# Front of a batch over two half turns, and attention sums divided out of PSUM, in the last stage of a graph network

## The diff under test

A sixth role g is put into the turns: the front's batch norm, residual add and statistics of batch i+3 run in steps 5 to 7 of a turn, and its layer norm scale, transposes and linear product (f) in steps 0 to 5 of the next. The maxima of a batch go to steps 0 to 3, two a step, and the linear product from step 6 to step 4, the transposes of s2 from step 7 to step 5. The copy of the attention sums out of PSUM is gone: VectorE takes the reciprocals from the denominators in PSUM after the maxima of step 3, and ScalarE divides the eight tiles from PSUM into SBUF right after. The residual add of GpSimd moves to step 0 of the next turn. There is one turn more at the start (13 in place of 12), and the fifth turn is taken out of the loop. In the long parts of the diff the lines taken out, which stand above, are left out.

```diff
@@ -1278,7 +1278,7 @@
         TOP, LOW, SHF = (sb(l3, n, [P, NT]) for n in ("TOP", "LOW", "SHF"))
         NV = 8
         V = [sb(l3, f"v{k}", [P, T]) for k in range(NV)]
-        ATT = sb(l3, "ATT", [P, NT, D + 1])
+        ATT = sb(l3, "ATT", [P, NT, D])
         REC = sb(l3, "REC", [P, NT])
         XR = sb(l3, "XR", [P, NT, D])
         XO = sb(l3, "XO", [P, NT, D])
@@ -1299,8 +1299,8 @@
         m_ok = Signal("m_ok", NT)
         e_ok = Signal("e_ok", NT)
         att_pe = Signal("att_pe", NT, credit=NV)
-        att_ok = Signal("att_ok", 2, credit=2)
-        rec_ok, scaled_ok = Signal("rec_ok", 1), Signal("scaled_ok", 2)
+        att_ok = Signal("att_ok", 1, credit=1)
+        rec_ok = Signal("rec_ok", 2)
         sum_ok = Signal("sum_ok", 1, credit=1)
         res_ok = Signal("res_ok", 2)
         front_norm, back_norm = Norm("front", 1, 0), Norm("back", 1, 1)
@@ -1322,17 +1322,17 @@
 
             return column.broadcast_to([P, P])
 
-        def turns(eng, step, n=NT, last=B - 2):
-
-            def turn(i, stages="cmfko"):
-                for q in range(n):
+        def turns(eng, step):
+
+            def turn(i, stages="cmfgko"):
+                for q in range(NT):
                     step(q, *((i, plus, 1) if name in stages else None
-                              for name, plus in (("c", 0), ("m", 1), ("f", 2), ("k", -1), ("o", -2))))
-            for i, stages in ((-2, "f"), (-1, "mf"), (0, "cmf"), (1, "cmfk")):
+                              for name, plus in (("c", 0), ("m", 1), ("f", 2), ("g", 3), ("k", -1), ("o", -2))))
+            for i, stages in ((-3, "g"), (-2, "fg"), (-1, "mfg"), (0, "cmfg"), (1, "cmfgk")):
                 turn(i, stages)
-            with eng.Fori(2, last) as i:
+            with eng.Fori(2, B - 3) as i:
                 turn(i)
-            for i, stages in ((B - 2, "cmko"), (B - 1, "cko"), (B, "ko"), (B + 1, "o")):
+            for i, stages in ((B - 3, "cmfko"), (B - 2, "cmko"), (B - 1, "cko"), (B, "ko"), (B + 1, "o")):
                 turn(i, stages)
 
         with nc.Block() as block:
@@ -1360,58 +1360,69 @@
                     settle(act)
                     nc.scalar.activation(V[j % NV][:, :], V[j % NV][:, :], ACT.Exp, bias=SC[:, index(b), 1, j:j + 1]).then_inc(e_ok.sem, 1)
 
...
+                def features(f, h):
+                    x3t_pe.reach(act, f, h + 1)
+                    nc.scalar.activation(F3[:, h * HALF:(h + 1) * HALF], PS[:, PF, :], ACT.Copy).then_inc(f_ok.sem, 1)
+
+                def slopes(m, h):
+                    d_pe.reach(act, m, h + 1)
+                    settle(act)
+                    nc.scalar.activation(DB[:, index(m), h * HALF:(h + 1) * HALF], PS[:, PF, :], ACT.Copy, scale=ALPHA - 1.0).then_inc(d_ok.sem, 1)
+
+                def normal(g):
+                    if later(g, 0):
+                        zt_pe.reach(act, ahead(g, -1), 2)
+                    settle(act)
+                    nc.scalar.activation(Z3[:, :], HW[:, index(g), 0:T], ACT.Identity, bias=bnp[:, 2, 4:5], scale=bnp[:, 2, 3:4]).then_inc(z_ok.sem, 1)
+
+                def linear(f, m):
+                    wh_pe.reach(act, f, 1)
+                    settle(act)
+                    for b0, b1, n in PARTS:
+                        t0, t1 = 3 * b0, 3 * b0 + n * (b1 - b0)
+                        nc.scalar.activation(HW[:, index(f), t0 * (D + 2):t1 * (D + 2)].rearrange("p (b n) -> p b n", b=b1 - b0),
+                                             PS[:, PS2 + b0:PS2 + b1, 0:n * (D + 2)], ACT.Copy).then_inc(wh_ok.sem, 1)
+                    wh_ok.reach(act, f, 2)
+                    if m:
+                        small.reach(act, m, 6)
+                        d_pe.reach(act, m, 2)
+                    settle(act)
+                    nc.scalar.activation(S12[:, :, :], tiles_of(f)[:, :, D:D + 2].rearrange("p t s -> p s t"), ACT.Copy).then_inc(s12_ok.sem, 1)
+
+                def divided(k):
+                    rec_ok.reach(act, k, 2)
+                    sum_ok.reach(act, ahead(k, -1), 1)
+                    settle(act)
+                    for t in range(NT):
+                        ins = nc.scalar.activation(ATT[:, t, :], att(t)[:, 0:D], ACT.Copy, scale=REC[:, t:t + 1])
+                    ins.then_inc(att_ok.sem, 1)
+
+                def step(q, c, m, f, g, k, o):
+                    if f and q == 2:
+                        features(f, 1)
+                    if m and q == 3:
+                        slopes(m, 1)
+                    if f and q == 5:
+                        linear(f, m)
                     if q < 2 and k:
                         exps(k, NT - 2 + q)
                     if q >= 2 and c:
                         exps(c, q - 2)
...
+                    if f and q in (0, 1):
+                        front_norm.act_scale(act, f, 1, X3, X3, x3_ok.sem, q)
+                    if f and q == 1:
+                        features(f, 0)
+                    if m and q == 2:
+                        slopes(m, 0)
+                    if k and q == 3:
+                        divided(k)
+                    if g and q == 5:
+                        normal(g)
+                    if o and q in (6, 7):
+                        if q == 6 and later(o, 0):
                             out_ok.reach(act, ahead(o, -1), 1)
                             settle(act)
...
+                        back_norm.act_scale(act, o, 1, XR, XO, res_ok.sem, q - 6)
 
                 act.sem_inc(att_ok.sem, att_ok.credit)
                 turns(act, step)
@@ -1439,27 +1450,28 @@
                     nc.gpsimd.tensor_copy(SC[:, index(m)], SCN[:, :, :]).then_inc(sc_ok.sem, 1)
                     nc.gpsimd.tensor_tensor(SHF[:, :], TOP[:, :], LOW[:, :], ALU.subtract).then_inc(small.sem, 1)
                     small.reach(pool, m, 7)
...
+                    nc.gpsimd.tensor_copy(tiles_of(m)[:, :, D:D + 1], ones2[:, :, :]).then_inc(ones_ok.sem, 1)
+
+                def residual(o):
+                    xa_ok.reach(pool, o, 1)
+                    att_ok.reach(pool, o, 1)
+                    if later(o, 0):
+                        res_ok.reach(pool, ahead(o, -1), 2)
                     settle(pool)
...
+                    nc.gpsimd.tensor_tensor(XR[:, :, :], XA[:, index(o)], ATT[:, :, :], ALU.add).then_inc(sum_ok.sem, 1)
+
+                def step(q, c, m, f, g, k, o):
+                    if f and q == 0:
                         front_norm.pool_rstd(pool, f, 1, shifts=True)
...
+                    if m and q == 4:
                         rows(m)
                     if c:
                         v_ok.reach(pool, c, q + 1)
                         nc.gpsimd.tensor_tensor(V[q % NV][:, :], V[q % NV][:, :], PENT[:, q, :], ALU.add).then_inc(m_ok.sem, 1)
...
+                    if o and q == 0:
+                        residual(o)
+                    if o and q == 5:
                         back_norm.pool_rstd(pool, o, 1, shifts=True)
...
                 nc.gpsimd.memset(ones2[:, :, :], 1.0).then_inc(ones2_ok, 1)
                 pool.wait_ge(ones2_ok, 1)
                 pool.sem_inc(sum_ok.sem, sum_ok.credit)
@@ -1467,8 +1479,6 @@
 
             @block.vector
             def _(dve):
...
                 def scores(c, q):
                     att_pe.reach(dve, c, q - NV + 1)
                     if q == 0:
@@ -1484,42 +1494,46 @@
                         s2_pe.reach(dve, m, 1)
                         if later(m, 0):
                             small.reach(dve, ahead(m, -1), 1)
...
+                    mx.reach(dve, m, 2 * q)
+                    settle(dve)
+                    for k in range(2):
+                        t = 2 * q + k
+                        nc.vector.tensor_tensor_reduce(JUNK[k][:, :], PENN[:, t, :], bank2(PS2), 1.0, 2 * BLOCKED,
                                                        ALU.add, ALU.max, MX[:, t:t + 1]).then_inc(mx.sem, 1)
 
...
+                def added(g, h):
+                    if h == 0:
+                        x3_in.reach(dve, g, 1)
+                        if later(g, 0):
+                            xa_ok.reach(dve, ahead(g, -1), 1)
+                            x3t_pe.reach(dve, ahead(g, -1), 2)
+                    zt_pe.reach(dve, g, h + 1)
+                    settle(dve)
+                    hs = slice(h * HALF, (h + 1) * HALF)
+                    nc.vector.tensor_tensor(flat(X3[:, :, :])[:, hs], flat(XA[:, index(g)])[:, hs], PS[:, PF, :], ALU.add).then_inc(y_ok.sem, 1)
+
+                def step(q, c, m, f, g, k, o):
                     if c:
                         scores(c, q)
...
+                    if m and q < 4:
+                        maxima(m, q)
+                    if k and q == 3:
+                        att_pe.reach(dve, k, NT)
                         settle(dve)
...
+                        for b0, b1, n in PARTS:
+                            t0, t1 = 3 * b0, 3 * b0 + n * (b1 - b0)
+                            nc.vector.reciprocal(REC[:, t0:t1].rearrange("p (b n) -> p b n", b=b1 - b0),
```

(129 more changed lines are left out.)

## What the kernel has to compute

```python
x = _layernorm(x + _L2_gnn_ref(x, adj, ...), axis=-1)     # its last batch norm and this layer norm: "front"
def _L3_gnn_ref(h, adj_matrix, W, a):                     # h (8, 1024, 128)
    Wh = jnp.einsum('bnf,fo->bno', h, W)
    a1, a2 = (a[:Fout, 0], a[Fout:, 0])
    s1 = Wh @ a1
    s2 = Wh @ a2
    e = s1[:, :, None] + s2[:, None, :]
    e = jnp.where(e >= 0, e, ALPHA * e)
    e = jnp.where(adj_matrix[None] == 0, -jnp.inf, e)
    attention = jax.nn.softmax(e, axis=-1)
    return jnp.einsum('bij,bjo->bio', attention, Wh)
x = _layernorm(x + _L3_gnn_ref(x, adj, L3_gnn_W, L3_gnn_a), axis=-1)   # "back"
```

## Baseline

| what | before |
|---|---|
| median of the runs | 1347.58 us |
| the profiled execution's own time | 1342.13 us |
| its span | 1340.0 us |
| TensorE busy over the span | 1112.6 us (83%) |
| VectorE | 723.4 us (54%) |
| ScalarE | 545.7 us (41%) |
| GpSimd | 373.4 us (28%) |
| last stage, VectorE: scores L1479, maxima L1491 with their reads | 80.2, 76.6 and 5.2 us |
| last stage, VectorE: statistics L433 and L438, adds L1508, small ones L479 and L1522 | 13.2 + 13.1 and 10.3, 11.0, 4.0 + 1.6 us |
| last stage, TensorE: sums L1533, linear product L1548 | 136.8, 30.0 us |
| last stage, GpSimd: masks L1453 | 135.7 us |
| mean of one: score L1479, mask L1453, exponential L1361, add of half a batch L1508 | 1270, 2132, 1143, 686 ns |

### Its profile

One profiled execution on the slowest core, in us unless ns is written; L12 is line 12 of the kernel. 1 busy time (PEld: TensorE's weight loads), 2 busy tenths in 40 slices (PEclk: granted clock), 3 DMA queues, 4 the chain that ended last, 5 costly groups with the idle time before them and its releaser, 6 DMA issues. The chain is left out here.

```text
span 1340.0 us, 17226 instructions
## 1 busy us (share of the span) xinstructions
PE 1112.6 (83%) x5950; PEld 937.6 (70%) x5950; DVE 723.4 (54%) x1553; ACT 545.7 (41%) x971; POOL 373.4 (28%) x326
## 2 busy tenths in 40 slices
PE   4878899999999999999998898579874577777772
PEld 3656778878878788788786787458732476677772
DVE  6425564564654645735537443265444477777781
ACT  6113342343333433433334330044262356666665
POOL 0010100121121301310203003080054177777784
PEclk8989999999999999999999999889987689888887
DMA  6100000010010100100100000020023100000001
GB/s 225 31 16 0 16 1 1 16 31 0 16 31 0 33 14 1 46 0 16 47 0 16 16 0 33 4 75 32 0 95 125 63 17 17 32 31 31 32 17 47
DMA packets 35972, 41.07 MB, mean 31 GB/s; under 512 B 1453, under 2 KB 29273, under 8 KB 35929
## 3 DMA queue, kind: packets, MB, share of 16 engines
q1 hardware_dynamic: 35842, 40.51, 9.0%
q10 hardware_dynamic: 86, 0.02, 0.0%
HBM read 27.94 MB, written 8.39 MB: 27 GB/s over the span
## 5 line engine op out<-in xcount | busy, mean ns | idle before, releaser
L701 ACT ACTIVATE gate<-PS,cols 128x256 f32<-128x256 f32 (+2 forms) x312 | 155.2, 565 | 206.6 <-PE PS L91 195.4
L1533 PE MATMUL PS<-HW,v 128*128 128x129 f32 (+1 forms) x1024 | 136.8, 294 | 21.2 <-ACT ATT L1375 14.7
L1533 PEld LDWEIGHTS PS<-HW,v 128*128 128x128 f32 x1024 | 130.9, 209 | 25.6 <-issue 19.0
L1453 POOL TENSOR_TENSOR v<-v,PENT 128x1024 f32<-128x1024 f32 x64 | 135.7, 2132 | 45.0 <-DVE v L1479 44.7
L89 PE MATMUL PS<-XSh,WIh 128*128 128x256 f32 (+2 forms) x312 | 116.1, 372 | 17.0 <-DVE XSl L746 13.5
L89 PE MATMUL PS<-ATh,N0h 128*128 128x512 f32 x320 | 126.5, 395 | 3.2 <-DVE N0l L783 2.4
L90 PE MATMUL PS<-ATl,N0h 128*128 128x512 f32 x320 | 125.5, 392 | 0.0
L91 PE MATMUL PS<-ATh,N0l 128*128 128x512 f32 x320 | 125.4, 392 | 0.0
L89 PE MATMUL PS<-ATh,N1h 128*128 128x512 f32 x256 | 106.2, 415 | 12.7 <-DVE N1l L783 12.7
L756 DVE TENSOR_TENSOR IG<-gate 128x256 f32<-128x256 f32 (+2 forms) x48 | 23.9, 499 | 171.0 <-ACT gate L701 171.0
L496 POOL TENSOR_SCALAR VE<-MV 128x8 f32<-128x8 f32 x16 | 6.2, 387 | 390.0 <-DVE MV L438 390.0
(11 more groups left out here) (240 smaller groups left out, 2446.7 us busy)
## 6 DMA issues: line engine op xcount, KB each, us to landing
NAT<-in_adj_dram SPq DMA_DIRECT2D x8, 512.0 KB, 7.4
XL<-in_x_dram SPq DMA_DIRECT2D x8, 512.0 KB, 3.9
XN<-in_x_dram SPq DMA_DIRECT2D x8, 512.0 KB, 3.7
x_dram<-Z SPq DMA_DIRECT2D x8, 512.0 KB, 3.0
XA<-x_dram SPq DMA_DIRECT2D x8, 512.0 KB, 3.1
XA<-X SPq DMA_DIRECT2D x8, 512.0 KB, 2.9
out_dram<-XO SPq DMA_DIRECT2D x8, 512.0 KB, 3.2
XL<-x_dram SPq DMA_DIRECT2D x4, 512.0 KB, 3.3
```

Of the source, the lines that this page charges most:

```text
L701: nc.scalar.activation(gates[g][:, 0:n], PS[:, g, 0:n], ACT.Tanh if g == GATE_G else ACT.Sigmoid, bias=col(C_LSTM + 4 * (p - 1) + g)).then ...
L1453: nc.gpsimd.tensor_tensor(V[q % NV][:, :], V[q % NV][:, :], PENT[:, q, :], ALU.add).then_inc(m_ok.sem, 1)
L1533: mm = nc.tensor.matmul(att(t), V[j % NV][:, t * P:(t + 1) * P], wh(b, j), start=(j == 0 and t % 3 == 0), stop=(j == NT - 1), skip_group_c ...
```

## Measured

Slower: a run takes 2.2% more time than it did.

The change makes the kernel slower: 1374.65 us median (1373.79 to 1380.92) against 1345.58 us for the kernel before (the three runs of the page before and one more, 1342.53), a ratio of 1.0215 with a 95% interval of 1.0155 to 1.0274. The profiled execution's span grew from 1340.0 to 1372.5 us. Lines are now those of the changed kernel.

A forecast was written before the change was run, and what follows sets the result against it. The prediction took a ring of engines, none full, as the bound: turns of 34.7 to 36.7 us against 34.1, full turns about 5 us more, start 3 more, fifth turn and end giving some back; 1351 us, range 1332 to 1366.

The forecast's parts named there:

- a ring from the maxima over the divisions: Last stage: maxima, divisions, sums, linear product and next front's adds and statistics close a turn of 34.7 to 36.7 us.
- The four full turns: Last stage: idle time moves from the maxima to the adds, costing about 5 us more in all.
- the term for two sums and the linear product: TensorE behind the divisions in a full turn: two sums and the linear product take 5.5 to 7.5 us.
- The terms ahead of it and behind it: Full turn: before, maxima 14.2, reciprocals 0.6 us; after, eviction to normalization 1.6, 1.1, 1.24, transposes to statistics 0.5, 1.4, 2.5, 2.9.
- The start: Start of the last stage: a further turn there costs some 3 us.
- Turn 5 without a new front: Late in the last stage: the fifth turn, lacking the new front, gives back 2 or 3 us.
- The direct division: End of the last batch: dividing directly shortens it by about 3 us, offset partly by coarser maxima.
- VectorE's wait for the s2 rows: VectorE ahead of the maxima: 63.2 us in 8 waits goes, and the idle time moves to the adds.

## Looking back

### Why the prediction was wrong

The main cause of the slowdown is that the division stands late in two queues, behind the last maximum on VectorE and behind a slope copy and an exponential on ScalarE, while TensorE's next two sums, and the linear product directly behind them, wait for it. With the plain copy put back ahead of that slope copy and the new order kept, the kernel took 1342.38 us, 32 us less than the changed one. With the division left as it is but moved ahead of the slope copy and the exponential, and its reciprocals one step earlier, it took 1349.02. With the reciprocals alone moved it gained nothing, 1378.07 us.

The prediction had the main mechanism: a ring from the maxima over the divisions, two sums, the linear product, the batch norm and the adds back to the next turn, which it added up to 34.7 to 36.7 us. What failed is the step from there to the total. It forecast 1351 us, some 3 us more than before, and the profiled execution grew by 32.5. A turn is one batch's pass, counted from 0; turns 1 to 4 are full, and turn 5 has no new front.

- The four full turns failed most: they were to "cost about 5 us more in all" and cost 17.9. Of the 12.9 us between, about 7.4 are the turn itself, 37.5 us on average where the middle of the forecast is 35.7. Another 4.1 are the turn before, taken as 34.1 us four times though turn 1 had taken only 30.25 there (it rose to 36.50), and the rest comes of putting 6.4 us, four times 1.6, at about 5.
- Within the turn, the term for two sums and the linear product, 5.5 to 7.5 us, was too small: 6.19 and 1.80 us up to the next start, 8.0. The terms ahead of it and behind it came out nearly as added up, 14.1 us from the first score to the reciprocals' end against 14.8, and 12.2 from that next start to the end of the statistics against 11.2. After the pause of 4.3 us the two sums ran at a granted clock of 0.57, close to the lower of the two levels, 1.2 GHz, in 6.35 us; without the pause, with the copy, they ran at 1.00 in 3.83. With otherwise unread transposes in the pause the pair ran in 3.83 us in four turns of five, and the kernel took 1366.77 us, so the clock's part is about 8 of the 29 us (11.7 in turns 1 to 5 of the profiled execution). The Trainium skill, "TensorE: Matmul & The Clock Gate", section "What's actually happening", says that the throttled state is the default and activity releases it; these clocks, 0.57 behind the pause and 1.00 without it, agree.
- The ring has a twin that the prediction left out: statistics, GpSimd's reciprocal roots, the scaling, transposes, two older sums, both slopes and an exponential, all in front of the division on ScalarE. In one full turn of the trace it ended at 1199.35 us and the reciprocals at 1199.29. The run with only the reciprocals moved showed that ScalarE's side is enough to hold the division. In the run with the pause filled ScalarE was free 0.8 us ahead of it, and the reciprocals held it just as long.
- The start was forecast at 3 us more and took 8.2 more by the start of turn 1. Batch 1's front gets its first add at about the same time in both kernels (1048.32 us before, 1049.02 after), but reaches its linear product 3.7 us later, since batch 0's slopes (1062.67 to 1066.40) now stand between its transposes and the product. Batch 2's adds and statistics then stand ahead of the first scores.
- Turn 5 without a new front was to give back 2 or 3 us and gave nothing, 34.24 us against 34.11: VectorE stood still 10.3 us at its end, until TensorE had worked off what stood behind the division and came to the next shifts. Turn 6 was not priced and rose from 22.72 to 28.70 us; TensorE waits 9.52 us for the division in it. With the copy put back these two turns take 26.54 and 23.54, so the gain of turn 5 was there and the division's place took it.
- The direct division was to save about 3 us at the end, less something for coarser maxima, and from turn 7 on the time is the same (52.29 and 52.63 us). With the copy put back in the new order that stretch takes 58.47 us, and with the direct division alone in the old order 53.9. So a saving shows in the new order only, and what else the order adds at the end takes it back.

Right was that VectorE's wait for the s2 rows would go and come back ahead of the adds (63.2 us before, 69.2 after). What the prediction did not separate is the dividing from its place. In the old order the direct division alone took 1348.42 us, a ratio of 1.0009, though the sums behind it came 3.7 us later. And the split of the front is no loss in the full turns: with the copy kept, the four take 122.3 us against 132.3 before, and turn 5 7.6 us less. The start (8.3 us more), turn 6 (0.8) and the end (6.2) take most of that back, so that this kernel is only 0.3% faster than the one before.

The Trainium skill, "Perfetto Trace Analysis", section "Tensor Engine Instruction (MATMUL, LD_WEIGHTS)", calls ScalarE, VectorE and GpSimd strict first in, first out. The run with early reciprocals agrees: the division's reciprocals were ready at about 1204.9 and it started at 1208.20, behind a slope copy and an exponential.

What stays open: the 6.6 us between the early division and the copy. The division takes 2.17 us where the copy takes 1.10 and still lets TensorE pause 1.5 to 1.8 us in place of 0.42, with a pair of sums at 5.47 us in two turns; the two were not separated. Moving the division ahead on ScalarE alone was not run.

### What to carry to other kernels

When a copy that frees a bank is replaced by an operation with more operands, price the queue in front of it on every engine that now has a say, not only its own duration: here the same eight divisions per batch cost 32 us more than the copy at the end of two queues, and 6.6 us more when they stood earlier in both. In a ring of queues, look for the second chain that ends at the same moment, since moving one of the two gives nothing (1378.07 us with the reciprocals alone moved, 1349.02 with both). And count the first and last turns from their own rows: the pipeline's full turn was 34 us before, but the first one only 30.

### What the runs showed of the hardware

With transposes filling most of TensorE's pause, idle stretches of 2.19 and 2.23 us were left ahead of the same two sums in two turns of one run. They were followed by a granted clock of 1.00 and of 0.68, and the two turns took 35.2 and 37.0 us: the clock's cost was not the same in each turn of one schedule. Eight divisions out of PSUM into SBUF took ScalarE 2.17 us and eight in place in SBUF 2.43 (with the copy kept), so reading PSUM for them was not slower.
